# Routing between attention and a mixture of experts: the second norm's scale taken from the first norm's moments, both norms made by ScalarE in place, batches written out

## The diff under test

The second norm's moments are no longer taken: with variance v of the sum, the second scale is worked out on POOL as (v (1 + 1e-6) + 1e-11)^-0.5 beside the first, (v + 1e-5)^-0.5, in one power of 16 values a partition instead of two powers of 8. ACT makes the first norm from the sum straight into `xf` (in place of x, which the residual has used) and the second straight into `xh`; `xb`, VectorE's normalising and ACT's copy into `xf` are gone. TensorE transposes from `xf`. ACT's turned copies now alternate with its first norm, tile by tile. `yn` has two buffers and all statistics have a place for each batch, semaphores are separate for y and the sum, VectorE works up to two batches ahead, POOL's portions of scatters are cut 5, 7 and 4, with roots between them for batches two ahead, and ACT makes the norm of y for batch b + 2 behind the norms of batch b. The loops over batches are written out.

```diff
         w1, w2 = keep["w1_0"], keep["w2_0"]
         xh = s.sb("xh", [P, TILES, ROW])
         home = s.sb("home", [P, TILES + XT // P])
-        yn = s.sb("yn", [P, TB, C])
-        xb = s.sb("xb", [P, TB, C])
-        stats = s.sb("stats", [P, 3, TB, 6])
-        mv = s.sb("mv", [P, 3, TB, 2])
-        veps = s.sb("veps", [P, 3, TB])
-        rstd = s.sb("rstd", [P, 3, TB])
-        nmean = s.sb("nmean", [P, 3, TB])
-        shift = s.sb("shift", [P, 3, TB])
-        mhalf = s.sb("mhalf", [P, TB])
+        yn = s.sb("yn", [P, 2, TB, C])
+        stats = s.sb("stats", [P, 2, B, TB, 6])
+        mv = s.sb("mv", [P, 2, B, TB, 2])
+        veps = s.sb("veps", [P, B, 3, TB])
+        rstd = s.sb("rstd", [P, B, 3, TB])
+        nmean = s.sb("nmean", [P, B, 2, TB])
+        shift = s.sb("shift", [P, B, 3, TB])
+        mhalf = s.sb("mhalf", [P, 2, TB])
         xfT = s.sb("xfT", [P, 2, CT, P])
         wg = s.sb("wg", [P, CT, E])
         before = s.sb("before", [P, P], BF16)
...
                 pool.memset(zeros[:], 0.0).then_inc(consts, 1)
                 pool.wait_ge(consts, 4)
-                def roots(n, call):
-
-                    pool.wait_ge(aggr, call * TB + TB)
+                def roots_y(b):
+
+                    pool.wait_ge(y_aggr, b * TB + TB)
                     settle(pool, keep["passed"])
-                    pool.tensor_scalar(veps[:, n], mv[:, n, :, 1], MOE_EPS if n == 2 else LN_EPS, None, ALU.add
-                                       ).then_inc(ve_done, 1)
-                    pool.tensor_scalar(nmean[:, n], mv[:, n, :, 0], -1.0, None, ALU.mult).then_inc(ve_done, 1)
-                    pool.wait_ge(ve_done, call * 2 + 2)
-                    pool.tensor_tensor(rstd[:, n], veps[:, n], mhalf[:], ALU.pow).then_inc(root_done, 1)
-                    pool.wait_ge(root_done, call + 1)
-                    pool.tensor_tensor(shift[:, n], nmean[:, n], rstd[:, n], ALU.mult).then_inc(rs, 1)
+                    pool.tensor_scalar(veps[:, b, 0], mv[:, 0, b, :, 1], LN_EPS, None, ALU.add).then_inc(y_ve, 1)
+                    pool.tensor_scalar(nmean[:, b, 0], mv[:, 0, b, :, 0], -1.0, None, ALU.mult).then_inc(y_ve, 1)
+                    pool.wait_ge(y_ve, b * 2 + 2)
+                    pool.tensor_tensor(rstd[:, b, 0], veps[:, b, 0], mhalf[:, 0], ALU.pow).then_inc(y_root, 1)
+                    pool.wait_ge(y_root, b + 1)
+                    pool.tensor_tensor(shift[:, b, 0], nmean[:, b, 0], rstd[:, b, 0], ALU.mult).then_inc(y_rs, 1)
+
+                def roots_x(b):
+
+
+                    pool.wait_ge(x_aggr, b * TB + TB)
+                    settle(pool, keep["passed"])
+                    pool.tensor_scalar(veps[:, b, 1], mv[:, 1, b, :, 1], LN_EPS, None, ALU.add).then_inc(x_ve, 1)
+                    pool.tensor_scalar(veps[:, b, 2], mv[:, 1, b, :, 1], 1.0 + MOE_EPS, LN_EPS * MOE_EPS, ALU.mult, ALU.add
+                                       ).then_inc(x_ve, 1)
+                    pool.tensor_scalar(nmean[:, b, 1], mv[:, 1, b, :, 0], -1.0, None, ALU.mult).then_inc(x_ve, 1)
+                    pool.wait_ge(x_ve, b * 3 + 3)
+                    pool.tensor_tensor(rstd[:, b, 1:3], veps[:, b, 1:3], mhalf[:], ALU.pow).then_inc(x_root, 1)
+                    pool.wait_ge(x_root, b + 1)
+                    pool.tensor_tensor(shift[:, b, 1:3], nmean[:, b, 1:2].to_broadcast([P, 2, TB]), rstd[:, b, 1:3], ALU.mult
+                                       ).then_inc(x_rs, 1)
                 def scatter(b, first, last):
...
                         pool.indirect_dma_start(d["xs"], bass.IndirectOffsetOnAxis(ap=slot[:, k, t:t + 1], axis=0),
                                                 xh[:, t, :], None).then_inc(scattered, 16)
-                roots(0, 0)
-                roots(1, 1)
-
-                cuts = (0, 5, 10, K * TB)
-                for b in range(-1, B - 1):
-                    for n, (norm, ahead) in enumerate(((0, 2), (2, 1), (1, 2))):
-                        if b + ahead < B:
-                            roots(norm, 3 * (b + 1) + 2 + n if b + 2 < B else 3 * B - 1)
-                        if b >= 0:
-                            scatter(b, cuts[n], cuts[n + 1])
-                scatter(B - 1, 0, K * TB)
+                roots_y(0)
+                roots_y(1)
+                roots_x(0)
+                roots_x(1)
+                for b in range(B):
+                    scatter(b, 0, 5)
+                    if b + 2 < B:
+                        roots_y(b + 2)
+                    scatter(b, 5, 12)
+                    if b + 2 < B:
+                        roots_x(b + 2)
+                    scatter(b, 12, K * TB)
                 pool.wait_ge(scattered, 16 * K * TILES)
             @block.vector
             def _(dve):
                 dve.wait_ge(consts, 3)
-                def moments(n, src, call):
+                def moments(b, n, stat, aggr):
+                    for t in range(TB):
+                        dve.bn_stats(stats[:, n, b, t], head_tile(b, t)).then_inc(stat, 1)
+                    dve.wait_ge(stat, b * TB + TB)
                     settle(dve, keep["passed"])
                     for t in range(TB):
-                        dve.bn_stats(stats[:, n, t], src(t)).then_inc(stat, 1)
-                    dve.wait_ge(stat, call * TB + TB)
-                    settle(dve, keep["passed"])
-                    for t in range(TB):
-                        dve.bn_aggr(mv[:, n, t], stats[:, n, t]).then_inc(aggr, 1)
+                        dve.bn_aggr(mv[:, n, b, t], stats[:, n, b, t]).then_inc(aggr, 1)
+
+                def moments_y(b):
+                    moments(b, 0, y_stat, y_aggr)
                 def residual(b):
                     dve.wait_ge(xf_in, b * 16 + 16)
                     for t in range(TB):
                         dve.wait_ge(yn_done, b * TB + t + 1)
                         dve.tensor_tensor(head_tile(b, t), tile(xf, b, t).rearrange("p (g w) -> p g w", g=NG),
-                                          by_group(yn, t), ALU.add).then_inc(x1_done, 1)
+                                          by_group(yn[:, b % 2], t), ALU.add).then_inc(x1_done, 1)
                     dve.wait_ge(x1_done, b * TB + TB)
-
-                def normalise(b, call):
-                    dve.wait_ge(rs, call + 1)
-
-                    dve.wait_ge(xf_kept, b + 1)
-                    for t in range(TB):
-                        dve.tensor_scalar(by_group(xb, t), head_tile(b, t), mv[:, 1, t, 0:1], rstd[:, 1, t:t + 1],
-                                          ALU.subtract, ALU.mult).then_inc(xf_done, 1)
-                    dve.wait_ge(xf_done, b * TB + TB)
+                    settle(dve, keep["passed"])
+                    moments(b, 1, x_stat, x_aggr)
                 STEPS_B = 10
...
                     dve.nop().then_inc(counting, 1)
                 START = 2
-                moments(0, lambda t: head_tile(0, t), 0)
+                moments_y(0)
+                moments_y(1)
                 residual(0)
-                moments(1, lambda t: head_tile(0, t), 1)
-
-                def body(b):
-                    moments(0, lambda t: head_tile(b + 1, t), b * 3 + 2)
-                    if not isinstance(b, int):
-                        pick_experts(b - 1)
-                    normalise(b, b * 3 + 1)
-                    moments(2, lambda t: xb[:, t], b * 3 + 3)
-                    residual(b + 1)
-                    moments(1, lambda t: head_tile(b + 1, t), b * 3 + 4)
-
-                body(0)
                 dve.wait_ge(c_in, 16 * 8)
                 dve.tensor_copy(xh[:, :, C], home[:, 0:TILES]).then_inc(homes, 1)
                 dve.wait_ge(consts, 4)
...
                 dve.memset(total[:], 0.0).then_inc(step, 1)
                 dve.tensor_scalar(efirst[:], ei[:], float(CAP), None, ALU.mult).then_inc(step, 1)
                 dve.wait_ge(step, START)
-                with dve.Fori(1, B - 1) as b:
-                    body(b)
-                pick_experts(B - 2)
-                normalise(B - 1, 3 * B - 2)
-                moments(2, lambda t: xb[:, t], 3 * B - 1)
-                pick_experts(B - 1)
+                residual(1)
+                for b in range(B):
+                    if b + 2 < B:
+                        moments_y(b + 2)
+                    pick_experts(b)
+                    if b + 2 < B:
+                        residual(b + 2)
                 n = START + STEPS_B * B
...
             @block.scalar
             def _(act):
                 act.nop().then_inc(turn_kept, 2)
-                act.nop().then_inc(xf_kept, 1)
-
-                def norm_y(b, call):
-                    act.wait_ge(rs, call + 1)
+
+                def norm_y(b):
+                    act.wait_ge(y_rs, b + 1)
+                    settle(act, keep["passed"])
+                    if b >= 2:
+
+                        act.wait_ge(x1_done, (b - 1) * TB)
+                    for t in range(TB):
```

(61 more changed lines are left out.)

## The program it belongs to

```python
def _layernorm(x, axis=-1, eps=1e-05):
    m = jnp.mean(x, axis=axis, keepdims=True)
    v = jnp.var(x, axis=axis, keepdims=True)
    return (x - m) / jnp.sqrt(v + eps)
...
x = x + _layernorm(attention(_layernorm(x)))
x = x + _layernorm(ffn(_layernorm(x)))
...
def ffn(x):                       # E, K, D, F = 8, 2, 256, 1024; EPS = 1e-06
    scores = xf @ Wg
    w, idx = jax.lax.top_k(scores, K)
    w = jax.nn.softmax(w, axis=-1)
    mu = jnp.mean(xf, axis=-1, keepdims=True)
    var = jnp.var(xf, axis=-1, keepdims=True)
    xhat = (xf - mu) * jax.lax.rsqrt(var + EPS)
    normed = xhat[None, :, :] * gamma[:, None, :] + beta[:, None, :]
    h = jax.nn.relu(jnp.einsum('end,edf->enf', normed, W1) + b1[:, None, :])
    out = jnp.einsum('enf,efd->end', h, W2) + b2[:, None, :] + xf[None, :, :]
    cw = jnp.sum(w[..., None] * jax.nn.one_hot(idx, E, dtype=w.dtype), axis=1)
    return jnp.einsum('ne,end->nd', cw, out)
```

## Where the time went without the edit

| | |
|---|---|
| time, median of 3 runs | 1384.96 us (1384.59 to 1385.72) |
| the profiled execution: time, span | 1390.55 us, 1388.9 us |
| busy share of the span | PE 79%, DVE 62%, ACT 46%, POOL 42% |
| routing, from its first VectorE instruction to the experts' first fetch | 738.65 to 888.40 us of the span |
| within 738 to 888.4 us, busy | POOL 94.39 us, DVE 84.33, ACT 51.32, PE 45.15 |
| moved by DMA, 850 to 880 and 880 to 888.4 us | 146 and 106 GB/s |

### Its profile

How to read it: one execution, slowest core, us unless ns; L and a number is a source line. 1 busy time by engine, 2 the same in 40 slices (tenths; PEclk the granted TensorE clock), 3 DMA queues, 4 the chain that set the end, 5 groups by cost and what they waited for, 6 DMA issues and landing times. The chain is left out here.

```text
span 1388.9 us, 24979 instructions
## 1 busy us (share of the span) xinstructions
PE 1095.2 (79%) x7713; PEld 827.1 (60%) x7713; DVE 858.8 (62%) x2044; ACT 640.2 (46%) x1111; POOL 588.1 (42%) x675
## 2 busy tenths in 40 slices
PE   5957199999999999999981542199999999999900
PEld 3523155555555555555540532199999999999900
DVE  5726188777777777767705863055555555555567
ACT  2620056555555555555672642044444444444444
POOL 4204045555454555545573677212222222322227
PEclk9978599999999999999996555599999999999965
DMA  4954124444444434443234423424244143241173
GB/s 145 378 210 141 51 88 143 146 145 145 145 146 145 145 139 145 142 146 124 93 145 131 159 73 118 159 100 153 64 171 171 45 171 121 90 170 46 45 257 121
DMA packets 93841, 189.92 MB, mean 137 GB/s; under 512 B 27604, under 2 KB 58596, under 8 KB 85508
## 3 DMA queue, kind: packets, MB, share of 16 engines
q1 hardware_dynamic: 82912, 163.09, 33.2%
q0 software_dynamic: 7680, 22.09, 4.6%
q10 hardware_dynamic: 3176, 3.84, 0.9%
HBM read 109.44 MB, written 79.02 MB: 136 GB/s over the span
## 5 line engine op out<-in xcount | busy, mean ns | idle before, releaser
L769 ACT ACTIVATE att_pt<-att_ps_s 128x1024 f32<-128x1024 f32 (+3 forms) x384 | 297.0, 814 | 237.2 <-PE att_ps_s L684 232.8
L798 DVE TENSOR_REDUCE att_pm<-att_ps_m 128x1 f32<-128x512 f32 (+1 forms) x512 | 308.4, 652 | 113.0 <-PE att_ps_m L651 63.9
L1505 ACT ACTIVATE moe_hf<-moe_ps_h,moe_b 128x256 f32<-128x256 f32 x288 | 134.1, 475 | 226.5 <-PE moe_ps_h L1461 222.1
L647 PE MATMUL att_ps_m<-att_k,att_q 128*128 128x512 f32 (+3 forms) x576 | 189.0, 393 | 11.5 <-DVE att_pm L793 10.1
L592 POOL TENSOR_SCALAR_AFFINE_SELECT att_pt<-att_pt 128x512 f32<-128x512 f32 x128 | 81.7, 638 | 252.5 <-ACT att_pt L769 252.5
L684 PE MATMUL att_ps_s<-att_q,att_k 128*128 128x512 f32 (+3 forms) x576 | 168.6, 383 | 17.4 <-DMA att_q<-att_mt 12.1
L1414 POOL DMA_INDIRECT ys<-moe_o,moe_home x72 | 74.2, 1031 | 184.6 <-DVE moe_o L1544 171.7
L684 PEld LDWEIGHTS att_ps_s<-att_q,att_k 128*128 128x128 f32 x576 | 92.3, 194 | 66.3 <-issue 26.9
L1538 DVE TENSOR_TENSOR moe_hTl<-moe_hf,moe_hTh 128x256 fp32r<-128x256 f32 x288 | 124.1, 431 | 9.9
L647 PEld LDWEIGHTS att_ps_m<-att_k,att_q 128*128 128x128 f32 x576 | 106.3, 198 | 38.6 <-issue 12.0
L582 POOL TENSOR_TENSOR att_rec<-att_sums,att_minus 128x16 f32<-128x16 f32 x33 | 95.9, 2907 | 55.8 <-ACT att_sums L755 55.8
(11 more groups left out here) (198 smaller groups left out, 2592.3 us busy)
## 6 DMA issues: line engine op xcount, KB each, us to landing
att_raw<-in_w SPq DMA_DIRECT2D x16, 1024.0 KB, 5.8
ws<-att_raw_hi SPq DMA_DIRECT2D x16, 1024.0 KB, 5.0
ws<-att_raw SPq DMA_DIRECT2D x16, 1024.0 KB, 7.0
moe_rows<-xs SPq DMA_DIRECT2D x38, 258.0 KB
weights_w_0h<-ws SPq DMA_DIRECT2D x8, 1024.0 KB
weights_w_0l<-ws SPq DMA_DIRECT2D x8, 1024.0 KB
att_q<-qs SPq DMA_DIRECT2D x44, 128.0 KB
att_k<-ks SPq DMA_DIRECT2D x44, 128.0 KB
```

Of the source, the lines that this page charges most:

```text
L647: ins = pe.matmul(out[:, end - keys:end], qg[slot][:, h // 2, i * P:(i + 1) * P], kg[slot][:, h, k0:k0 + keys], start=not whole, stop=not ...
L769: act.activation(pt[:, blk % NPT, 2 * p:2 * p + 2, off:CH], ps_s[k % 2][:, :, off:CH], ACT.Exp, scale=HS ** -0.5).then_inc(ex_done, 1)
L798: return dve.tensor_reduce(pm[:, g % 2, place, h:h + 1], src, AX.X, ALU.max)
L1505: act.activation(hf[:, f % NHB], ps_h[f % NHB][:], ACT.Relu, bias=b1[r][:, f:f + 1]).then_inc(hf_done, 1)
```

## Forecast, written ahead of the run

POOL's 64 row scatters were taken to pace routing, which ends once scatters and pads land. Scatters ending 3.5 us sooner and pads starting 1.5 us sooner, sharing queues, gave 3 us: 1382 us, range 1376 to 1389.

## Measured

The kernel needs nearly the same time, 0.45% less.

The kernel after takes 1379.37 us (1377.34 to 1380.43, 6 runs) against 1385.01 us (1384.59 to 1387.26, 6 runs) for the kernel before: ratio 0.9955, 95% interval 0.9943 to 0.9966, and the medians 5.6 us apart. 1382 us had been forecast, in a range of 1376 to 1389.

What follows compares the result with a forecast made beforehand.

Steps and rivals of the forecast that it cites:

- four chains out of twelve: Routing on POOL: four of its twelve root chains are removed, among them the one in the tail; no separate time given.
- POOL paces routing: Between attention and experts: 64 row scatters issued one by one by POOL set the pace, about 82 of 100 us.
- 1.29 us for each scatter: POOL's scatters in routing: 963 ns each plus 20.0 us of issue time over 62 of them make 1.29 us each.
- the first scatter comes about 4 us sooner: Start of routing's scatters on POOL: the first goes out at about 775 us instead of 779.
- batches 1 and 2 wait for ACT: Routing: ACT's y norm stands behind five scatters on POOL, so these batches wait; batch 2 starts near 834.5 us.
- ACT's second job is nearly hidden: ACT in routing: making xf, 4.04 us a batch, is nearly hidden by mixing with turned copies 1.17 us apart.
- the end of the scatters: POOL's last 32 scatters in routing: run to 876 us instead of 879.4, so scatters end 3.5 us sooner.
- The layout: Routing laid out from durations: first scatter about 775 us, batch 2 near 834.5, 32 scatters to 876.
- the pads share the end: Routing's end: pads start 1.5 us sooner, scatters end 3.5 sooner; both share the queues, so the end gains 3 us.
- The way to the slower side: ACT's fixed order and late-fetched code delay the last gate to about 853; end 4 us later, 1389 us; slower 0.19.

## Afterwards

### Why the prediction was right, and where its sum was off

**The main cause.** Routing ends with POOL: from its first row scatter on it never rests for long (0.91 us at most in the kernel after), and it runs both the 64 scatters and the root chains (add, negate, power, multiply) that turn moments into scale and shift. Taking the second norm's scale from the first norm's moments takes the third root chain of each batch away, and that is enough for the whole gain: with loops written out and one set of moments, but the old order, VectorE's norm and ACT's copy kept, the kernel takes 0.9958 (0.9941 to 0.9974) of the time before, against 0.9955 (0.9943 to 0.9966) for the whole change. First to last scatter then takes 92.7 us instead of 99.2. With the third moments put back on VectorE, but not the chain on POOL, it measured 0.9948 (0.9931 to 0.9965), so it isn't VectorE's work that counted. Two chains given back to POOL inside the last scatters, in the kernel after, took 5.1 us.

**The arithmetic of it.** Between scatters a chain of 8 values adds 2.9 us in the kernel before (842.13 to 845.33, less the usual 0.30):

```profile
841.17 0.96 POOL L995 DMA_INDIRECT xs<-route_xh,route_slot  x1 [0.30 <-issue]
842.21 0.25 POOL L981 TENSOR_SCALAR route_veps<-route_mv 128x8 f32<-128x8 f32 x1
...
842.86 1.67 POOL L985 TENSOR_TENSOR route_rstd<-route_veps,route_mhalf 128x8 f32<-128x8 f32 x1
...
845.33 1.08 POOL L995 DMA_INDIRECT xs<-route_xh,route_slot  x1 [0.52 <-issue]
```

The joint chain, which makes both scales of a batch with one power of 16 values, adds 4.45 us in the kernel after (791.43 to 796.18, less 0.30):

```profile
790.47 0.96 POOL L1008 DMA_INDIRECT xs<-route_xh,route_slot  x1 [0.30 <-DVE route_mv L1035]
...
792.44 2.94 POOL L997 TENSOR_TENSOR route_rstd<-route_veps,route_mhalf 128x16 f32<-128x16 f32 x1
...
796.18 1.09 POOL L1008 DMA_INDIRECT xs<-route_xh,route_slot  x1 [0.51 <-issue]
```

With one set of moments in the old order, three chains of 2.9 us go from between the scatters and two grow by 1.55: 8.7 less 3.1 is 5.6 us. A wait of 0.7 us for moments ahead of the first of the old chains goes too, and 6.5 were measured between first and last scatter. The forecast counted four chains out of twelve as gone, but put nothing down for the wider power.

**Right: POOL paces routing.** The forecast rested on the 64 scatters and on no engine's share of busy time. TensorE, busiest over the span, had nothing to do with it. It took 1.29 us for each scatter; the last 32 of the kernel after come 1.27 us apart (830.79 to 870.07 us in 31 steps). The 1.29 is a mean that also holds the longer waits behind root chains.

**Right: the first scatter comes about 4 us sooner, and much of that is lost again.** The forecast put the first scatter at 775 us instead of 779, and then let batches 1 and 2 wait for ACT, so that batch 2 starts at 834.5. In the trace of the kernel before it started at 836.10:

```profile
836.10 0.96 POOL L995 DMA_INDIRECT xs<-route_xh,route_slot  x1 [0.30 <-issue]
```

Counted from routing's first moments the first scatter comes 4.6 us sooner (35.8 against 40.4), and the first of batch 2 is 3.8 us sooner (93.6 against 97.4). Batches 1 and 2 do wait for slots at the end of a path through ACT, but only 0.6 us each beyond the usual 0.30:

```profile
801.99 0.96 POOL L1008 DMA_INDIRECT xs<-route_xh,route_slot  x1 [0.90 <-DVE route_slot L1089]
...
830.79 0.96 POOL L1008 DMA_INDIRECT xs<-route_xh,route_slot  x1 [0.91 <-DVE route_slot L1089]
```

With the first norm given back to VectorE both waits are gone, and first to last scatter takes 95.9 us instead of 97.1. Nor is the early start needed: the kernel with one set of moments in the old order keeps the late first scatter (40.7 us) and is as fast. In the kernel after one more chain falls behind the first scatter, 2.9 us, and the two waits are 1.2 us more, so that first to last scatter takes 97.1 us instead of 92.7. Of 4.9 us won ahead of the first scatter 4.4 are given back behind it.

**Right: ACT's second job is nearly hidden.** In the middle of a batch the turned copies stayed 1.17 us apart, since the norm of 0.59 us falls into ACT's wait for TensorE. Giving that norm back to VectorE in the kernel after measured 0.9943 (0.9927 to 0.9960) of the time before: the same within the intervals.

**Mis-sized: the end of the scatters.** They were laid out to end 3.5 us sooner. The last one went out 6.8 us sooner after the first moments (132.9 against 139.7 in the second trace of the kernel before). The layout was late in three places, by 3.5 us in all. Its first scatter stood 36.4 us behind the first moments and went out 35.8 behind them. It gave 59.5 us from there to batch 2, which took 57.8. And it gave 41.5 us to the last 32 scatters at 1.29 us each, which took 40.2.

**Wrong: the pads share the end.** The forecast read 31.3 us of pad issue, held that pads and scatters share the queues, and of the scatters' 3.5 us gave the end only 3. No run shows such a share: the profile lists the software-issued transfers, such as the scatters, and the hardware-issued ones, such as the pads, in two queues (q0 and q1), and a second trace of the same kernel issues its pads in about 9 us and has SyncE through 23 us before the end. What does end the stage is POOL's drain of 5.29 us behind the landing of its last scatter, the same in all traces, and ahead of it the scatters alone count. So the whole of what POOL saved reached the end: 147.8 us of routing in the second trace of the kernel before, 141.1 after, 6.7 us, against 5.6 in the medians and 6.2 by the ratio; routing's first moments start at 734.00 to 738.65 us in these traces, though attention is the same code in all, which limits how closely they can agree.

**The way to the slower side did not come.** It wanted ACT's fixed order and late code to move the last gate, the last of TensorE's products for picking experts, to 853 us; the last gate was through at 839.3. Nor was it the change that brought it there from the 845.8 us of the first trace before: the second trace, of the unchanged kernel, has 838.6. Writing the loops out did nothing by itself: 1.0011 (1.0001 to 1.0020). The Trainium skill, Runtime: NRT & Kernel Launch, section Instruction fetch mechanics, says that a taken branch whose target lies outside the two pages of code at hand forces a fetch and stalls the engine. The first trace of the kernel before has waits of 5.1 and 3.2 us on ACT in the last batch that could be such a stall, which no run shows; a second trace of the same loops has none and its scatters stand at the same times, so nothing of this gain can be put down to it.

**What stays open.** What the order of the batches and ACT's norms in place are worth each below some 0.2% isn't resolved. Separate places for each batch's statistics and semaphores came with the shorter chains in every kernel that had them, and weren't tried alone; the chains' arithmetic leaves little for them. Why the pads of one execution were issued so slowly is open too.

### What to carry to other kernels

When one engine issues every row transfer of a stage, count all it does between the first and the last transfer: a small scalar chain there cost its full time here, while whole passes on the other engines, off that path, cost nothing measurable. Starting the transfers earlier gains only if no work slides in behind them. Price the transfers of the kernel before and after by the same measured step, and price what a joint instruction costs more, not only what it saves. And take a second trace of the kernel before when its profiled execution lies well off its median, before a term is built on a row of it.

### What the hardware showed unexpectedly

POOL needed 5.29 us (5287 ns, in one trace 5292) to drain at the block's end after its indirect transfers had landed, in every trace. SyncE drained there in 7 ns, and ACT in 257 to 259 ns in six traces and 2056 ns in two. At the end of the attention stage's block POOL drained in 0.73 us, in the trace before and in that after; whether the indirect transfers make the difference wasn't tried alone. POOL's power took 1.67 us for 8 values a partition and 2.94 for 16, so that one wide power saves only 0.4 us against two narrow ones. And the same eight pad transfers took 31.3 us to issue in one execution of a kernel and 9 in another.
